# Expert stage: the gated values of the next unit turned ahead of the output of a unit

## The edit

The transposes of unit n + 1 go between `before_activation(n + 2)` and `output(n)`; those of unit 0 go ahead of the loop. ACT and DVE copy the turned values of unit n + 1 after they have done the activation of unit n + 2. The copy of the second half's gate matmul (`save_gates(1)`) goes one turn of the loop later. No instruction is added or taken away.

```diff
             activate(1)
+            save_hidden(0)
             for n in range(SLOTS):
-                save_hidden(n)
                 if n < 2:
                     row_sum(4 + 2 * n)
                     row_sum(5 + 2 * n)
-                if n == 0:
+                if n == 1:
                     save_gates(1)
                 if n + 2 < SLOTS:
                     activate(n + 2)
+                if n + 1 < SLOTS:
+                    save_hidden(n + 1)
...
             hidden(1)
+            hidden_rest(0)
             for n in range(SLOTS):
-                hidden_rest(n)
                 if n:
                     add_y(n - 1)
                 if n + 2 < SLOTS:
                     hidden(n + 2)
+                if n + 1 < SLOTS:
+                    hidden_rest(n + 1)
                 if n == 2:
                     logits(1)
...
             before_activation(1)
+            turn_hidden(0)
             for n in range(SLOTS):
-                turn_hidden(n)
                 if n + 2 < SLOTS:
                     load_expert(n + 2)
                     before_activation(n + 2)
+                if n + 1 < SLOTS:
+                    turn_hidden(n + 1)
                 output(n)
```

## The program it belongs to

```python
pre = jnp.einsum('bsd,edf->ebsf', h, w1) + b1[:, None, None, :]
act = jnp.stack([jnp.tanh(pre[0]), jax.nn.gelu(pre[1], approximate=False), jax.nn.silu(pre[2])])
expert_out = jnp.einsum('ebsf,efd->ebsd', act, w2) + b2[:, None, None, :]
...
for i in range(TOP_K):                      # two experts
    j = top_idx[:, 0, i]                    # chosen by the first token
    moe_out = moe_out + top_val[..., i:i + 1] * expert_out[j, batch_idx]
x = _layernorm(x + moe_out, axis=-1)
```

## Where the time went without the edit

| what | value |
| --- | --- |
| time, median of 3 runs (lowest to highest) | 739.76 us (739.59 to 740.66) |
| profiled execution: its own time, its span | 738.95 us, 737.2 us |
| PE busy, share of the span | 692.8 us, 94% |
| DVE, ACT, POOL busy | 71%, 57%, 48% |
| 664 to 722 us: PE busy | 58.00 of 58.00 us, granted clock 1.00 |
| 657.5 to 664 us: PE busy | 4.42 of 6.50 us, granted clock 0.74 |
| 722 to 737.2 us: PE busy | 7.11 of 15.20 us, granted clock 0.92 |
| DVE, choice for blocks 4 to 7 | from 654.85 us to 658.27 us, then a layer norm, then `ht_lo` at 658.76 us |
| start of the transposes in two units that follow each other | 670.57 us and 676.94 us |

### Profiler output for the unedited kernel

The page is one execution under the profiler, slowest core; times in us unless marked ns, Lnnn a source line. Parts: engine busy times, 40 slices in busy tenths (PEclk is TensorE's granted clock), DMA queues, the critical chain, the costliest instruction groups (busy, mean ns, idle before and its releaser), DMA issues.

```text
span 737.2 us, 12245 instructions
## 1 busy us (share of the span) xinstructions
PE 692.8 (94%) x3396; PEld 578.3 (78%) x3396; DVE 521.1 (71%) x1006; ACT 419.0 (57%) x1682; POOL 356.2 (48%) x342
## 2 busy tenths in 40 slices
PE   6999899989999999999999999999998667989995
PEld 5888778878888888888888888888886546778884
DVE  6887623467777787788787887887888897364544
ACT  4554333567676776776777776777776533433221
POOL 5444431566466466466466566566758745100000
PEclk9999999999999999999999999999999898999999
DMA  9642001346656556566665656665666330000001
GB/s 283 232 156 88 29 29 58 110 160 195 194 175 197 182 176 216 175 187 209 191 190 189 205 189 185 192 205 176 218 199 203 109 128 1 1 15 14 30 15 44
DMA packets 115195, 105.99 MB, mean 144 GB/s; under 512 B 13236, under 2 KB 81332, under 8 KB 115128
## 3 DMA queue, kind: packets, MB, share of 16 engines
q1 hardware_dynamic: 115128, 105.20, 44.8%
HBM read 69.50 MB, written 35.65 MB: 143 GB/s over the span
## 4 chain that ended last, share of the span: by engine, by line
PE 80%; DVE 10%; issue 3%; ACT 3%; POOL 2%; DMA 1%; SPq 0%; POOLq 0%; DVEq 0%
PE bank L1468 8%; PE bank L1470 8%; PE bank L1469 8%; PE bank L1505 7%; PE bank L1506 7%; PE bank L1507 7%; PE bank L1483 7%; PE bank L1346 5%; PE bank L1356 3%; PE bank L1358 3%; PE bank L1357 3%; PE bank L1600 2%; PE bank L1599 2%; PE bank L1601 2%; PE bank L1623 2%
## 5 line engine op out<-in xcount | busy, mean ns | idle before, releaser
L800 ACT ACTIVATE sx<-sx,neg_max 128x128 f32<-128x128 f32 x256 | 99.8, 391 | 88.4 <-DVE neg_max L1102 88.4
L548 POOL TENSOR_TENSOR q_rstd<-q_ms,neghalf 128x4 f32<-128x4 f32 x64 | 64.5, 1007 | 161.7 <-DVE q_ms L1061 161.2
L1505 PE MATMUL bank<-wo_hi,at_hi 128*128 128x512 f32 x256 | 107.7, 421 | 16.2 <-DVE at_lo L923 16.2
L1506 PE MATMUL bank<-wo_lo,at_hi 128*128 128x512 f32 x256 | 102.3, 400 | 0.0
L1507 PE MATMUL bank<-wo_hi,at_lo 128*128 128x512 f32 x256 | 102.1, 399 | 0.0
L808 ACT ACTIVATE sx<-sx,rsum 128x128 f32<-128x128 f32 x256 | 81.3, 391 | 6.4 <-DVE rsum L1106 6.4
L793 ACT ACTIVATE junk<-bank 128x128 f32<-128x128 f32 x256 | 66.3, 272 | 16.1 <-PE bank L1470 16.0
L923 DVE TENSOR_TENSOR pt_lo<-pt,pt_hi 128x512 fp32r<-128x512 f32 x64 | 55.2, 863 | 27.8 <-ACT pt_hi L714 27.6
L548 POOL TENSOR_TENSOR rstd<-ve,neghalf 128x1 f32<-128x1 f32 (+1 forms) x18 | 10.7, 594 | 131.0 <-DVE ve L1038 125.4
L1070 DVE TENSOR_TENSOR q_n<-bank,q_rstd 128x512 f32<-128x512 f32 x64 | 44.3, 692 | 40.2 <-POOL q_rstd L548 40.2
L1483 PEld LDWEIGHTS bank<-k_t,q_t 128*128 128x128 f32 x512 | 66.8, 191 | 5.0 <-issue 0.2
(11 more groups left out here) (201 smaller groups left out, 1782.0 us busy)
## 6 DMA issues: line engine op xcount, KB each, us to landing
q_dram<-q_b SPq DMA_DIRECT2D x64, 256.0 KB, 2.2
q_t<-q_dram SPq DMA_DIRECT2D x256, 64.0 KB, 2.1
p_dram<-p_b SPq DMA_DIRECT2D x64, 256.0 KB, 2.2
pt<-p_dram SPq DMA_DIRECT2D x256, 64.0 KB, 2.0
raw<-wq_t SPq DMA_DIRECT2D x32, 256.0 KB, 2.9
raw<-wo_t SPq DMA_DIRECT2D x32, 256.0 KB, 3.0
w_raw<-w SPq DMA_DIRECT2D x24, 256.0 KB, 2.9
cols<-x_cols SPq DMA_DIRECT2D x8, 256.0 KB, 3.4
```

Source lines behind the costliest of these rows:

```text
L548: return pool.tensor_tensor(dst, src, neghalf[:, 0:n], ALU.pow)
L800: ins = act.activation(sx[:, h, :], sx[:, h, :], ACT.Exp, bias=neg_max[:, h:h + 1], accum_out=esum[:, h:h + 1])
L1505: pe.matmul(pb[4][:], at_hi[:, h, :], hi, start=(h == 0), stop=False)
L1506: pe.matmul(pb[4][:], at_hi[:, h, :], lo, start=False, stop=False)
```

## On the chip

The kernel now needs 0.87% less time.

The kernel after takes 733.93 us (median of 6 runs, 733.3 to 734.89), the kernel before 740.66 us in the same comparison (6 runs, 739.59 to 741.34). The ratio is 0.9913, with a 95% interval of 0.9900 to 0.9926: about 6.4 us less, between 5.5 and 7.4 (the medians lie 6.7 us apart). The profiled execution took 733.51 us, with a span of 731.7 us.

A forecast was written before the change was run, and what follows sets the result against it. TensorE was taken to set the expert stage's time. Savings of 2.3 + 1.6 + 2.8 - 0.2 = 6.5 us, all on the path that sets the end, took 739.8 to 733.2 us, range 732.0 to 735.4.

The forecast's parts named there:

- Only three places can give anything: Expert stage, 664 to 722 us: TensorE busy throughout, 6.4 us per unit in any order; only its three waits can give.
- The wait in unit 4: Output of unit 4: starts 2.54 us apart where 0.23 would do, 2.3 us lost; the change should remove it.
- two reasons together: Unit 4: the low part moves ahead of the choice in VectorE's list, and its transposes come one output earlier.
- The clock falls behind that wait: Behind unit 4's wait, nine matmuls take 3.72 us at the lower clock where 2.1 would do: 1.6 us lost.
- The last two outputs give 2.8 us: Last two outputs: each waits 1.26 us, about 1.4 by starts; outputs 13 and 14 then cover the copies, up to 2.8 us.
- less 0.2 us for the last transposes: Last turn: gated value and low part of unit 14, which frees the bank, are tight; 0.2 us charged.
- The way to slower: Turns in 15 units wait 0.8 us for gated value and bank: 12 us against 6.7, time 745 us; chance of slower 0.03.
- The gated value of unit 6: VectorE's list: the value the choice now delays, needed some 6 us later.

## Looking back

### Why the prediction was right

The kernel after takes 733.93 us where the kernel before takes 740.66, 6.4 us less by the ratio; the forecast was 733.2 us, from a saving of 6.5. The main cause is that TensorE no longer waits for the low part of the turned values at three places of the expert stage: in the output of unit 4, where the clock fell as well, and in the last two outputs. In unit 4 this is because VectorE takes the low part ahead of the choice of the experts; at the end, because the output of the unit before now runs while the turned values are copied. In the two traces the expert stage takes 110.60 us instead of 117.02: 4.02 us less around the output of unit 4, 2.77 us less at the end, and 0.42 us more in the units between.

1. *Only three places can give anything, because TensorE is busy throughout between them, and a unit takes 6.4 us whatever the order.* Right as to the gain. With the new order only from unit 13 on, the gain was that of the end alone (2.73 us in the trace of the stage), and the wait in unit 4 stood at 2.15 us as before. But the order is not quite free: a steady unit took 6.40 us with the new one and 6.38 with the old, and the twelve steps outside the two places took 0.42 us more. The kernel after with the choice put back shows the same 0.43 us more. The sum had nothing for this.

2. *The wait in unit 4 costs 2.3 us, and comes from VectorE's list, in which the choice of the second half's experts stands ahead of the low part.* Right in size (2.54 us by starts became 0.32, so 2.2) and cause, but the forecast named two reasons together, the place in VectorE's list and transposes one output earlier. Only the first counts. With the choice alone moved behind the low part, and the transposes and the layer norm left where they were, the wait was gone and the kernel took 735.63 us (ratio 0.9940, 0.9918 to 0.9962). With the transposes early and the choice and the layer norm put back in front, TensorE idled for 2.49 us and the kernel took 737.92 us. The early transposes did not hide the delay, they met it sooner: they need the one transpose bank, which is free only when the low part has been taken.

3. *The clock falls behind that wait and costs 1.6 us more.* Right. Behind the wait nine matmuls take 3.72 us at a granted clock of 0.54, 0.43 us apart at the lower of the two levels (1.2 GHz), where 0.23 us apart they would take 2.1. That it goes with how long TensorE idled was seen by moving only the second half of the choice: TensorE idled for 0.87 us in the same place, the matmuls behind it were 0.23 us apart, the granted clock was 1.00, and the stage became 2.80 us shorter although the wait itself shrank by only 1.28. Waits of 1.26 us at the end of the stage left the clock at 1.00 too. These are single traces; the mean clock of all executions agrees, with 0.984 for that kernel and 0.982 for the kernel before.

4. *The last two outputs give 2.8 us, less 0.2 us for the last transposes.* Right. Between the bias matmul and the next, 1.73 us by starts became 0.32 and 0.23; the last transposes start 0.29 us late. That makes 2.6 us by starts, as forecast, and 2.77 us in the stretch of the trace. The end alone, tried by itself, took the kernel to 737.42 us (ratio 0.9970, 0.9953 to 0.9988).

5. *The way to slower, each turn waiting for the gated value or the bank,* did not occur: of the turns only the last waits anew, for 0.29 us. The gated value of unit 6, which stands behind the choice now, was needed 6.0 us after the low part of unit 4 (664.65 against 658.67 us), as the forecast had it, and was done 2.9 us before that. The copy of the second half's gate matmul, which the change also moves one turn later, was not tried by itself; no wait of TensorE for it shows in the trace.

Term by term the forecast had 3.9 us for unit 4 with its clock, 2.6 for the end and nothing for the units between; the trace has 4.02, 2.77 and -0.42, and 0.05 at the beginning of the stage: 6.42. That the total came within 0.1 us of the forecast is in part luck, since two gains that were somewhat larger made up for a loss that was left out. Tried one by one, the two parts gave 4.29 and 2.73 us in their traces, 7.02 together, 0.60 more than the change. In this excess are the 0.42 us of the new order, which neither of the two kernels has between the two places, and 0.23 us of a shorter wait at the first transposes of the stage, by chance in the one run.

### What to carry to other kernels

Where one engine is busy throughout and waits only at a few places, look at each of them for what the engine that releases it had in its list just before; a side job of 3.4 us in VectorE's list cost 4 us of TensorE's time, and moving its two calls got them back. The reordering of the whole loop paid at the end, where there had been no other unit's work between two dependent steps; in between it cost 0.4 us. A wait must be priced with the clock behind it: here, shortening one from 2.15 to 0.87 us was worth more than twice the difference.

### What the runs showed of the hardware that was not expected

The granted clock was 0.54 or 0.55 over the 3.7 us behind waits of TensorE of 2.15 us (in the kernel before and with only the end reordered) and 2.49 us (with the choice put back), and it stayed at 1.00 behind 0.87 and 1.26 us. The matmuls of the output, of 512 columns each, started 0.43 us apart at the lower clock and 0.23 at the upper. The Trainium skill, on the page "TensorE: Matmul & The Clock Gate", in the section "Wait — 56ns, not 53.3ns?", has back-to-back matmuls of 512 columns start 426.7 ns apart at the lower clock and 215.7 ns at the upper. The trace agrees at the lower (0.43 us); at the upper it shows a little more, 0.23 us.

With one bank for transposes, starting a transpose earlier can lengthen a wait: the low part of unit 4, late behind the choice, cost 2.15 us of idling with the transposes late, and 2.49 us with them early.
